# Indices of picked weights held as bytes, and fewer patches copied at the image's right and lower edge

**Trace summary.** One profiled execution on the slowest core, in us unless ns is written; L12 is line 12 of the kernel. 1 busy time (PEld: TensorE's weight loads), 2 busy tenths in 40 slices (PEclk: granted clock), 3 DMA queues, 4 the chain that ended last, 5 costly groups with the idle time before them and its releaser, 6 DMA issues.

```text
span 170.2 us, 11522 instructions
## 1 busy us (share of the span) xinstructions
PE 99.8 (59%) x4894; PEld 93.6 (55%) x4894; DVE 121.2 (71%) x271; ACT 86.8 (51%) x253; POOL 74.5 (44%) x236
## 2 busy tenths in 40 slices
PE   0001317499869539941988169844994399649820
PEld 0001217488758439841977179734984398548710
DVE  4799996049479963999189936996399619992284
ACT  3486247921992079704990199308960780680000
POOL 0392049501970079103950198007910692696000
PEclk9999999879987956995699957995799879999995
DMA  5985599899988998799889998999869978799603
GB/s 193 396 366 236 130 289 392 343 384 323 336 297 239 421 361 294 271 359 393 285 287 317 412 333 286 299 406 361 286 233 390 361 246 291 259 308 318 242 0 123
DMA packets 35537, 51.35 MB, mean 302 GB/s; under 512 B 29280, under 2 KB 29408, under 8 KB 34592
## 3 DMA queue, kind: packets, MB, share of 16 engines
q1 hardware_dynamic: 34224, 40.93, 71.8%
q10 hardware_dynamic: 1296, 10.24, 14.6%
HBM read 16.96 MB, written 14.43 MB: 184 GB/s over the span
## 4 chain that ended last, share of the span: by engine, by line
DMA 31%; ACT 20%; ACTq 17%; DVE 12%; PE 6%; issue 6%; SPq 6%; DVEq 0%
DMA XG<-windows 18%; ACTq L121 15%; ACT WS L461 14%; DMA windows<-WIND 6%; DVE BLK L342 5%; PE conv_bank L538 5%; DMA XG<-XG 5%; SPq L150 3%; DVE BLK L346 3%; DMA XT<-x 2%; ACTq L461 1%; SPq L135 1%; ACT XN L431 1%; ACT WIND L442 1%; DVE YT L335 1%
## 5 line engine op out<-in xcount | busy, mean ns | idle before, releaser
L538 PE MATMUL conv_bank<-XG,WS 128*32 128x64 f32 x4800 | 87.8, 238 | 25.6 <-POOL WS L226 13.6
L538 PEld LDWEIGHTS conv_bank<-XG,WS 128*32 128x32 f32 x4800 | 82.6, 122 | 29.0 <-DMA XG<-XG 17.7
L226 POOL COPY WS<-WP 128x192 f32 x200 | 61.2, 359 | 74.3 <-issue 74.3
L461 ACT COPY WS<-WP 128x192 f32 x200 | 52.1, 352 | 56.5 <-issue 26.1
L521 PE MATMUL logit_bank<-GATE,CONST 128*100 128x8 f32 x40 | 6.4, 270 | 33.2 <-DVE GATE L300 33.2
L521 PEld LDWEIGHTS logit_bank<-GATE,CONST 128*100 128x100 f32 x40 | 5.5, 210 | 34.5 <-DVE GATE L300 18.5
L335 DVE STREAM_TRANSPOSE YT<-conv_bank 128x320 f32<-128x320 f32 x40 | 19.1, 496 | 7.0 <-PE conv_bank L538 7.0
L342 DVE STREAM_TRANSPOSE BLK<-YT 128x1024 f32<-128x1024 f32 x8 | 18.4, 2301 | 1.1
L442 ACT COPY WIND<-XN 128x2500 f32<-128x2500 f32 x6 | 14.3, 2387 | 0.2
L277 DVE TENSOR_SCALAR NEWT<-ROOT,VAR 128x1 f32<-128x1 f32 x8 | 2.2, 272 | 16.8 <-ACT ROOT L423 16.8
L286 DVE TENSOR_REDUCE ROWSUM<-XN 128x136 f32<-128x1360 f32 x8 | 12.2, 1527 | 0.0
(11 more groups left out here) (39 smaller groups left out, 55.2 us busy)
## 6 DMA issues: line engine op xcount, KB each, us to landing
XG<-XG SPq DMA_DIRECT2D x78, 247.5 KB, 3.5
XG<-windows SPq DMA_DIRECT2D x39, 250.0 KB, 4.2
windows<-WIND ACTq DMA_DIRECT2D x7, 1250.0 KB, 8.2
XT<-x SPq DMA_DIRECT2D x8, 512.0 KB, 5.2
out<-XT SPq DMA_DIRECT2D x7, 512.0 KB
XG<-ones SPq DMA_DIRECT2D x1, 1250.0 KB, 9.7
windows<-WIND ACTq DMA_DIRECT2D x1, 750.0 KB, 4.9
XG<-windows SPq DMA_DIRECT2D x3, 200.0 KB, 3.8
```

Of the source, the lines that this page charges most:

```text
L226: last = nc.gpsimd.tensor_copy(WS[:, at % RING, ACT_PAIRS + i, :], WP[:, bass.ds(index[i], PAIR)])
L461: last = nc.scalar.copy(WS[:, at % RING, i, :], WP[:, bass.ds(index[i], PAIR)])
L538: last = nc.tensor.matmul(o, WS[:, lot, i * 2 + b // 2, column:column + C], taps, start=kx == 0, stop=kx == TAPS - 1)
```

**Starting point.**

| | before |
|---|---|
| three runs | 175.44, 175.28, 171.64 us; median 175.28 us |
| profiled execution | 172.0 us, its span 170.2 us |
| VectorE, TensorE matmul, ScalarE, GpSimd busy | 121.2, 99.8, 86.8, 74.5 us |
| moved by DMA | 51.35 MB, mean 302 GB/s |
| granted TensorE clock, mean | 0.876 |
| chain that ended last, largest shares | DMA 31%, ScalarE 20%, ScalarE's sequencer (ACTq) 17%, VectorE 12% |

**Reference program.**

```python
B, C, H, W = x.shape                      # 32, 32, 32, 32
v_pad, h_pad = PS - H % PS, PS - W % PS   # PS = 8, so 8 and 8
x = jnp.pad(x, ((0, 0), (0, 0), (0, v_pad), (0, h_pad)))
patched = patchify(x, PS)                 # (800, C, 10, 10)
feat = patched.mean(axis=(2, 3))
logits = feat @ Wg + bg
probs = jax.nn.softmax(logits, axis=-1)
routing = jax.nn.one_hot(jnp.argmax(logits, axis=-1), E, dtype=probs.dtype) * probs
...
y = jax.lax.conv_general_dilated(patched, w_, (1, 1), 'SAME', dimension_numbers=('NCHW', 'OIHW', 'NCHW'))
return jax.nn.relu(y + b_[None, :, None, None])
...
combined = jnp.einsum('ne,encij->ncij', routing, outs)
...
x = x + _L0_conv_ref(_gn(x), L0_conv_Wg, L0_conv_bg, L0_conv_Wexp, L0_conv_bexp)
```

**Modification.** IDX holds 64 bytes in place of 64 words of 32 bits. As a byte reaches only 255, it holds the pair's number (0 to 63) and no longer its place in elements, and each copy multiplies it by 192 (PAIR) in its address. The register loads take as many values as before. The copy of patches into WIND covers, from the second group on, the 4 x 4 patches inside in full, of the patches at the right edge the first column, and of those at the lower edge the first row; the rest of these patches is zero for every image and stays from the first group.

```diff
--- before.py
+++ after.py
@@ -46,7 +46,7 @@
 
 def build(nc, x, wgs, wtab, ones, consts, out):
-    fp32, i32 = mybir.dt.float32, mybir.dt.int32
+    fp32, u8 = mybir.dt.float32, mybir.dt.uint8
     ALU, ACT, AX = mybir.AluOpType, mybir.ActivationFunctionType, mybir.AxisListType
 
     with ExitStack() as ctx:
@@ -80,7 +80,7 @@
         SUMS = sb("SUMS", [128, NP])
         LOGIT, LMINUS, LEXP, LCODE = (sb(n, [128, E]) for n in ("LOGIT", "LMINUS", "LEXP", "LCODE"))
         LMAX, LSUM, LPICK, PROB = (sb(n, [128, 1]) for n in ("LMAX", "LSUM", "LPICK", "PROB"))
-        IDX = [sb(f"IDX{u}", [1, INDICES], i32) for u in range(2)]
+        IDX = [sb(f"IDX{u}", [1, INDICES], u8) for u in range(2)]
         PTWO = [sb(f"PTWO{u}", [128, 2]) for u in range(2)]
         PBM = [sb(f"PBM{i}", [128, SPREAD]) for i in range(3)]
         PARTS = sb("PARTS", [128, SEG * SPREAD])
@@ -119,7 +119,7 @@
         def pick_rows(engine, g, at, count):
 
             return nc.values_load_multi_w_load_instructions(
-                IDX[g % 2][0:1, at:at + count], [engine.engine], min_val=0, max_val=(E * E - 1) * PAIR,
+                IDX[g % 2][0:1, at:at + count], [engine.engine], min_val=0, max_val=E * E - 1,
                 skip_runtime_bounds_check_because="VectorE holds the index between 0 and the table's last pair")[1]
 
         def held(lot, ky, width):
@@ -153,6 +153,18 @@
             return (WIND[:].rearrange("p (v h r s) -> p v h r s", v=NB, h=NB, r=WIN)[:, first:last],
                     bass.AP(XN, first * PS * PITCH,
                             [[PITCH * PITCH, 128], [PS * PITCH, last - first], [PS, NB], [PITCH, WIN], [1, WIN]]))
+
+        def patches_inside():
+            return (WIND[:].rearrange("p (v h r s) -> p v h r s", v=NB, h=NB, r=WIN)[:, 0:KEEP, 0:KEEP],
+                    bass.AP(XN, 0, [[PITCH * PITCH, 128], [PS * PITCH, KEEP], [PS, KEEP], [PITCH, WIN], [1, WIN]]))
+
+        def patches_right():
+            return (bass.AP(WIND, KEEP * PATCH, [[NP * PATCH, 128], [NB * PATCH, NB], [WIN, WIN]]),
+                    bass.AP(XN, W, [[PITCH * PITCH, 128], [PS * PITCH, NB], [PITCH, WIN]]))
+
+        def patches_below():
+            return (bass.AP(WIND, KEEP * NB * PATCH, [[NP * PATCH, 128], [PATCH, KEEP], [1, WIN]]),
+                    bass.AP(XN, H * PITCH, [[PITCH * PITCH, 128], [PS, KEEP], [1, WIN]]))
 
         def lay_even(e):
             return (bass.AP(WP, e * E * PAIR, [[E * E * PAIR, KP], [PAIR, E], [1, NW]]),
@@ -224,7 +236,7 @@
                     pool.wait_ge(conv_done, at - RING + 1)
                 for i in range(POOL_PAIRS):
                     last = nc.gpsimd.tensor_copy(WS[:, at % RING, ACT_PAIRS + i, :],
-                                                 WP[:, bass.ds(index[i], PAIR)])
+                                                 WP[:, bass.ds(index[i] * PAIR, PAIR)])
                 last.then_inc(pool_copied[lot], 1)
 
             def spread(g):
@@ -324,8 +336,8 @@
                         dve.wait_ge(act_copied[lot], g - 1)
                         dve.wait_ge(pool_copied[lot], g - 1)
                     dve.wait_ge(spread_ready, g - 1)
-                nc.vector.tensor_scalar(IDX[g % 2][:], pick_bank[0:1, 8:8 + INDICES], float(E * (E + 1) * PAIR),
-                                        float((E * E - 1) * PAIR), ALU.add, ALU.min).then_inc(index_ready, 1)
+                nc.vector.tensor_scalar(IDX[g % 2][:], pick_bank[0:1, 8:8 + INDICES], float(E * (E + 1)),
+                                        float(E * E - 1), ALU.add, ALU.min).then_inc(index_ready, 1)
                 nc.vector.tensor_copy(PTWO[g % 2][:], pick_bank[:, 0:SEG]).then_inc(own_ready, 1)
 
             def turn_lot(g, lot):
@@ -375,7 +387,9 @@
             dve.wait_ge(normalised, 2)
             dve.wait_ge(strip_written, 16)
             dve.wait_ge(windows_written, 16)
-            nc.vector.tensor_copy(*patches_of_image()).then_inc(windows_ready, 1)
+            nc.vector.tensor_copy(*patches_inside())
+            nc.vector.tensor_copy(*patches_right())
+            nc.vector.tensor_copy(*patches_below()).then_inc(windows_ready, 1)
             selection(0)
             gate(1)
             statistics(2)
@@ -439,7 +453,9 @@
                 act.wait_ge(normalised, g + 1)
                 if g > 0:
                     act.wait_ge(windows_written, 16 * g)
-                nc.scalar.copy(*patches_of_image()).then_inc(windows_ready, 1)
+                nc.scalar.copy(*patches_inside())
+                nc.scalar.copy(*patches_right())
+                nc.scalar.copy(*patches_below()).then_inc(windows_ready, 1)
 
             def write_first_windows():
                 cut = STRIP * NB * PATCH
@@ -458,7 +474,7 @@
                 if at >= RING:
                     act.wait_ge(conv_done, at - RING + 1)
                 for i in range(ACT_PAIRS):
-                    last = nc.scalar.copy(WS[:, at % RING, i, :], WP[:, bass.ds(index[i], PAIR)])
+                    last = nc.scalar.copy(WS[:, at % RING, i, :], WP[:, bass.ds(index[i] * PAIR, PAIR)])
                 last.then_inc(act_copied[lot], 1)
 
             def write_windows(g):
@@ -593,7 +609,7 @@
         for n in range(NP):
             lot, pair = n % LOTS, n // LOTS * 2 + b // 2
             at = lot * ACT_PAIRS + pair if pair < ACT_PAIRS else POOL_AT + lot * POOL_PAIRS + pair - ACT_PAIRS
-            c[b * NP + n, C_PAIR + at] = PAIR * (1 if b % 2 else E)
+            c[b * NP + n, C_PAIR + at] = 1 if b % 2 else E
     return c
 
 
```

**Forecast.** The prediction took a loop through ScalarE and nearly full DMA, close together, as the bounds. Load unchanged (0 us), multiplication free and about 1 us from the patches gave 174 us, within 166 to 179.

**After the run.** Slower: a run takes 17.6% more time than it did.

The changed kernel took 204.38 us (median of 4 runs, 201.94 to 207.12) against 174.13 us before (4 runs, 171.64 to 175.44). The ratio is 1.176, with a 95% interval of 1.150 to 1.201: slower by 18%. The profiled execution took 201.94 us, its span 200.1 us.

A forecast was written before the change was run, and what follows sets the result against it.

The forecast's parts named there:

- the load taken as unchanged, 0 us: Register loads of 25 values in each group: the change loads as many as before, so 0 us change.
- one read for each value: Register loads: reads, one for each value, queue behind DMA traffic; 1.74 us at best, 6.06 us in the median.
- The way to a clear gain: Register loads: if by words, bytes need a quarter of the reads, 6 to about 2 us; time about 165 us.
- the loop: Mid-run through ScalarE: index loads, 25 weight copies, exponential, VectorE's transposes, next indices; a group takes about 18.5 us.
- the second limit: DMA, sharing a group's time closely with the loop through ScalarE; busy 0.97 to 0.98 around the loads.
- the multiplication: Factor 192 in weight copies' addresses: expected free if folded; otherwise perhaps 0.05 us per copy, 1.2 us a group.
- The patches: ScalarE's patch copies: three smaller instructions save 0.5 us; 0.1 to 0.2 us survives per group, about 1 us over 6.
- the 0.5 us forecast: ScalarE's patch copies: 2.40 us becomes about 1.6 us plus some 0.3 us for two more starts.
- the 1 us forecast: Whole kernel: gain from smaller patch copies, 0.1 to 0.2 us surviving for each of 6 groups.
- Its own slower case: Weight copies: multiplication as one more register instruction, 1.2 us a group on the loop, ending at about 181 us.
- slower by over 2%: Whole kernel's time: outcome given chance 0.18, against 0.46 for within 2% and 0.36 for faster by over 2%.

**Why the prediction was wrong.**

**Main cause: the register loads.** The kernel became 18% slower (174.13 to 204.38 us) because a load of 25 bytes takes longer than a load of 25 words. By themselves, without DMA traffic, 25 words took 1.71 us and 25 bytes 5.24 us; in the kernel the median load went from 6.06 to 10.07 us. The changed kernel with words again, and everything else of the change kept, took 172.55 us, and its ratio to the kernel before was 0.9965 (0.992 to 1.001). With bytes and the patches copied in full as before it took 206.21 us.

**The step that failed: the load taken as unchanged, 0 us.** The prediction held that a load makes one read for each value, and as the change loads 25 values as before, it put the load at no change. The measured lengths say otherwise. One byte costs 277 ns and every further one 207 ns, and 25 16-bit values take as long as 25 bytes. One word costs 287 ns and two 487 ns, much like bytes, yet four words cost 323 ns and every further four 231 ns. The change took away this saving, and that made the load 3.5 us longer by itself (1.71 to 5.24 us) and 4.0 us in the kernel's median. That a load grows beside DMA traffic was right, but not that it grows read by read: from the lengths without traffic to those in the middle of the kernel, 25 words grew by 3.9 to 5.3 us and 25 bytes by 4.6 to 6.2 us. That words are fetched in fours is inferred from these steps, as no view shows a single read. Then 25 words are 7 reads and 25 bytes are 25. The one row that could have raised the doubt was the shortest load of before: 1.74 us for 25 values is 70 ns for each, little if 25 reads go one after another. The load beside 252 GB/s, read as 1.8 us, took 1.95 us; that changes nothing.

On this the Trainium skill, "Runtime: NRT & Kernel Launch", section "Instruction fetch mechanics", puts a TENSOR_LOAD at about 200 ns for each register, even in bulk; its section "Terms" has these loads take registers from HBM. The loads measured here read from SBUF. Bytes agree with that figure (207 ns for each further one), and words in number differ from it: 25 of them took 1713 ns, or 69 ns each, and for this kernel the measurement decides.

**The way to a clear gain had the sign wrong.** The prediction also named a case for a gain: if a load reads by words, bytes need a quarter of the reads, and the time would be about 165 us. By the steps above, loads do read several words at once, but bytes get no share of it: 25 bytes lie in 25 bytes of memory and took three times as long as 25 words in 100. Halves, with twice the memory, took 5262 ns, the same as bytes.

**Why all of it counted.** The prediction named the loop right: load, copies of weights, exponential, VectorE's transposes, next indices. It has no slack behind the load: four groups in the middle of the run became 16.5 us longer and their four loads 16.7 us. DMA, which ran close beside this loop as the second limit, lost its place: its share of the chain went from 31% to 2%, its mean rate from 302 to 257 GB/s, and its row of slices has holes. TensorE waited 46.3 us for GpSimd's weights, 13.6 us before. When each load took 13 bytes in place of 25, and was 5.5 us long in the median, the time was 175.37 us in one run, beside 172.9 us for the kernel before.

**Why it works only one way.** In the kernel with words again the loads happened to add up to 31.1 us, against 41.1 us before, and the time did not fall. DMA and the issue of DMAs were then 74% of its chain, in the one execution that was traced (175.47 us). So, as far as these runs show, a load shorter than before is covered by DMA, and one longer than before counts in full in the middle of the run: the two limits lay as close together as the prediction said, but the risk that follows from that, for any step that lengthens the loop, was given only to the multiplication.

**The multiplication: right that it costs no time here.** It was expected to be folded into the address arithmetic and is. Each copy of weights has one address instruction ahead of it before and after, the 14 more instructions of the program are the two more copies of patches in seven groups, and 20 copies take 5.16 us where they took 5.17 us. It is not wholly free: in the traces each of these address instructions takes 46 ns in the median where it took 37 ns, and the 20 copies are no longer for it.

**The patches: right in mechanism, too small to see.** Three copies take 1.90 us where one took 2.40 us, the 0.5 us forecast. ScalarE then waits for the next indices anyway. With words again, the smaller copies and the multiplication together gave 0.35% less, in an interval that includes no change as well as the 1 us forecast (0.6%).

**The range.** 166 to 179 us held no case in which the load itself becomes slower, though the trace of before showed it to be the longest single piece of the loop, 5 to 7 us of a group of 18.5 us, and of a kind whose cost for another type no row showed. Its own slower case, 181 us by a costly multiplication, lay outside the range too, though slower by over 2% had been given a chance of 0.18.

**What to carry to other kernels.**

A register load can hold up every engine that waits for its values, and it does not show as busy time: look for it in the chain of waits, under the sequencers. Hold what it loads as words of 32 bits, and load four or more neighbours at once and not one or two (every load measured here took neighbours). Narrowing the values saves a few bytes; it made the load three times as long by itself and 1.7 times in the kernel. When a change alters the type of something whose cost is known for one type alone, the range has to hold a case in which it costs several times as much, above all where the piece lies on a loop with no slack.

**What the runs showed of the hardware.**

- A register load from SBUF, with no DMA traffic, took 277 ns for one byte and 207 ns for each further one; 25 16-bit values took 5262 ns and 25 bytes 5242 ns. Of words it took 287 ns for one, 487 for two, 323 for four, 1713 for 25. Four words are faster than two.
- The load grows beside DMA traffic: 25 bytes 5.24 us alone, 7.65 us at 285 GB/s, 9.8 to 11.4 us in the middle of the kernel at 332 to 364 GB/s; 25 words 1.71 us alone, 5.6 to 7.0 us in the middle of the kernel before at 359 to 390 GB/s. The rate does not settle the length: with words again, the rest of the change kept, the loads in the middle took 4.3 to 5.3 us at 358 to 394 GB/s.
- The growth does not go by the number of reads. Against the lengths without traffic, the middle loads grew by 3.9 to 5.3 us for 25 words (7 reads, if they go by fours) in the kernel before, and by 4.6 to 6.2 us for 25 bytes in the changed kernel; the first loads, at 252 and 233 GB/s, grew by 0.2 us each. Why that is stays open; the two loads beside added traffic ran at different rates and did not settle it.
